# First attention: row maxima from pairs of 64-row products, and the keys' low halves on VectorE

### What is the reference?

```python
h = layernorm(x)
c_q, c_kv = h @ w_down_q.T, h @ w_down_kv.T           # 64 wide
q, k, v = up-projections of c_q, c_kv, c_kv           # 16 heads x 64
q, k = rope(q), rope(k)
attn = softmax(einsum('bhqd,bhkd->bhqk', q, k) / 8)   # 2048 x 2048 per head
out = einsum('bhqk,bhkd->bhqd', attn, v) @ w_out.T + x
```

### What does the change do?

A row maximum no longer takes the product of a 128-row query tile with both halves of a key chunk. It takes the high halves alone, in 64 rows, and two such products are issued together: one on rows 0 to 63 with the keys' copy `kb`, one on rows 64 to 127 with `ka`, into two neighbouring banks. A pair waits until both banks are free, and stands where the first of its two maxima stood. The maxima wait for the keys' high halves only; the scores wait for the low halves. The low halves of the rotated keys are subtracted by VectorE at a place of its own in its order, those of the queries still by Pool. The semaphore for low halves is split by kind.

```diff
--- before.py
+++ after.py
@@ -307,7 +307,7 @@
             g, end = NCH * h + c, KPAIR * (NCH * h + c + 1) + LAG
             for kind in "kq":
                 plan += [(rope_at(kind, h, c), "rope", (kind, h, c, part)) for part in range(2)]
-            plan += [(KPAIR * g - 12.5 + n / 2, "max", (g, n)) for n in range(NCH * QT)]
+            plan += [(KPAIR * g - 12.5 + n // 2, "max", (g, n)) for n in range(NCH * QT)]
             plan += [(KPAIR * g - 3.5, "shift", g), (end, "norm", g)]
             plan += [(end + 1.5, "turn", g), (end + 3, "out", g)] if h % 2 else []
         plan += [(STEPS * h - 15 + 2 * i, "v", (h, i)) for i in range(2)]
@@ -344,9 +344,9 @@
         scores = [ps(f"scores{i}", [P, CH], F32) for i in range(SCORES)]
         acc = [ps(f"acc{i}", [P, CH], F32) for i in range(2)]
         aux = [ps(f"aux{i}", [P, CH], F32) for i in range(AUX)]
-        (aux_full, aux_free, rope_turned, hi_ready, lo_ready, shift_ready, scores_ready, probs_ready, low_ready,
+        (aux_full, aux_free, rope_turned, hi_ready, shift_ready, scores_ready, probs_ready, low_ready,
          probs_used, inv_ready, norm_ready, v_own, weight_high, weight_ready, xa_full, x_ready) = (
-            sem(n) for n in ("aux_full", "aux_free", "rope_turned", "hi_ready", "lo_ready", "shift_ready",
+            sem(n) for n in ("aux_full", "aux_free", "rope_turned", "hi_ready", "shift_ready",
                              "scores_ready", "probs_ready", "low_ready", "probs_used",
                              "inv_ready", "norm_ready", "v_own", "weight_high",
                              "weight_ready", "xa_full", "x_ready"))
@@ -357,6 +357,8 @@
         unit_no = {w: n for n, w in enumerate(banked)}
         ropes = [arg[:3] for kind, arg in banked if kind == "rope" and arg[3] == 0]
         rope_no = {r: n for n, r in enumerate(ropes)}
+        of_kind = {r: n for kind in "qk" for n, r in enumerate(r for r in ropes if r[0] == kind)}
+        lo_ready = {kind: sem(f"{kind}_lo_ready") for kind in "qk"}
 
         def chunk(kind, h, c):
 
@@ -366,13 +368,12 @@
         with nc.Block() as block:
             @block.gpsimd
             def _(pool):
-                def rope_low(r):
+                def query_low(r):
                     kind, h, c = ropes[r]
                     a, b, cols = chunk(kind, h, c)
-                    dst = a if kind == "k" else b
                     pool.wait_ge(hi_ready, r + 1)
-                    pool.tensor_tensor(dst[0:LAT0, cols], roped[r % ROPED][0:LAT0, :], a[0:LAT0, cols], ALU.subtract
-                                       ).then_inc(lo_ready, 1)
+                    pool.tensor_tensor(b[0:LAT0, cols], roped[r % ROPED][0:LAT0, :], a[0:LAT0, cols], ALU.subtract
+                                       ).then_inc(lo_ready["q"], 1)
 
                 def low_half(n):
                     slot, wide = n % SLOTS, n % WIDE
@@ -392,13 +393,13 @@
                     pool.wait_ge(xa_full, 1)
                     pool.tensor_tensor(x[:], x[:], keep["xa"][:], ALU.add).then_inc(x_ready, 1)
 
-                work = [(math.floor(rope_at(*rope)) + 3.5, "rope", r) for r, rope in enumerate(ropes)]
+                work = [(math.floor(rope_at(*rope)) + 3.5, "rope", r) for r, rope in enumerate(ropes) if rope[0] == "q"]
                 work += [(n + 1, "low", n) for n in range(ALL)]
                 work += [(WEIGHTS_AT + 1.25 + i, "weight", i) for i in range(len(WEIGHTS))]
                 work += [(RESIDUAL_AT + 1.25, "residual", 0)]
                 for _, kind, n in sorted(work):
                     if kind == "rope":
-                        rope_low(n)
+                        query_low(n)
                     elif kind == "weight":
                         weight_low(n)
                     elif kind == "residual":
@@ -474,7 +475,7 @@
                         else:
                             dve.tensor_tensor(bank, bank, keep["sin"][:, cols], ALU.mult).then_inc(rope_turned, 1)
                             if r >= ROPED:
-                                dve.wait_ge(lo_ready, r - ROPED + 1)
+                                dve.wait_ge(lo_ready[ropes[r - ROPED][0]], of_kind[ropes[r - ROPED]] + 1)
                             dve.wait_ge(aux_free, unit_no["rope", (of, h, c, 0)] + 1)
                             dve.wait_ge(rope_turned, r + 1)
                             dve.tensor_tensor(roped[r % ROPED][:], bank, term[r % 2][:], ALU.add
@@ -504,6 +505,14 @@
                         rows = x[:, QT * c:QT * c + QT, :].rearrange("p t d -> p (t d)")
                         dve.tensor_tensor(rows, rows, bank, ALU.add).then_inc(aux_free, 1)
 
+                def key_low(r):
+
+                    kind, h, c = ropes[r]
+                    a, _, cols = chunk(kind, h, c)
+                    dve.wait_ge(hi_ready, r + 1)
+                    dve.tensor_tensor(a[0:LAT0, cols], roped[r % ROPED][0:LAT0, :], a[0:LAT0, cols], ALU.subtract
+                                      ).then_inc(lo_ready["k"], 1)
+
                 def negated_maxima(g):
 
                     dve.wait_ge(aux_free, unit_no["max", (g, NCH * QT - 1)] + 1)
@@ -524,9 +533,12 @@
                 dve.wait_ge(keep["rope_in"], 2 * 16)
                 work = [(at, 0, kind, arg) for at, kind, arg in units]
                 work += [(KPAIR * g - 4.9, 1, "reduce", g) for g in range(H0 * NCH)]
+                work += [(math.floor(rope_at(*rope)) + 2.9, 1, "low", r) for r, rope in enumerate(ropes) if rope[0] == "k"]
                 for _, _, kind, arg in sorted(work, key=lambda w: w[:2]):
                     if kind == "reduce":
                         negated_maxima(arg)
+                    elif kind == "low":
+                        key_low(arg)
                     elif kind == "norm":
                         normalise(arg)
                     else:
@@ -534,10 +546,28 @@
 
             @block.tensor
             def _(pe):
+                def fill_maxima(u, g, n):
+
+                    h, t, c = g // NCH, n % QT, n // QT
+                    if u + 1 >= AUX:
+                        pe.wait_ge(aux_free, u + 1 - AUX + 1)
+                    if n == 0:
+                        pe.wait_ge(hi_ready, rope_no["q", h, g % NCH] + 1)
+                    if t == 0:
+                        pe.wait_ge(hi_ready, rope_no["k", h, c] + 1)
+                    for half, keys in enumerate((kb[h % 2], ka[h % 2])):
+                        rows, queries = slice(LAT0 * half, LAT0 * half + LAT0), slice((t + half) * P, (t + half + 1) * P)
+                        pe.matmul(aux[(u + half) % AUX][:], qa[g % QRING][rows, queries],
+                                  keys[rows, c * CH:(c + 1) * CH], start=True, stop=True).then_inc(aux_full, 1)
+
                 def fill(kind, arg):
 
                     u = unit_no[kind, arg]
                     bank = aux[u % AUX][:]
+                    if kind == "max":
+                        if arg[1] % 2 == 0:
+                            fill_maxima(u, *arg)
+                        return
                     if u >= AUX:
                         pe.wait_ge(aux_free, u - AUX + 1)
                     if kind == "rope":
@@ -558,15 +588,6 @@
                             w, out = keep["wv"][:, h * DH0:(h + 1) * DH0], bank[:, t * DH0:(t + 1) * DH0]
                             pe.matmul(out, keep["ck1"][:, tok:tok + P], w, start=True, stop=False)
                             ins = pe.matmul(out, keep["ck2"][:, tok:tok + P], w, start=False, stop=True)
-                    elif kind == "max":
-                        g, n = arg
-                        h, t, c = g // NCH, n % QT, n // QT
-                        if n == 0:
-                            pe.wait_ge(hi_ready, rope_no["q", h, g % NCH] + 1)
-                        if t == 0:
-                            pe.wait_ge(lo_ready, rope_no["k", h, c] + 1)
-                        ins = pe.matmul(bank, qa[g % QRING][:, t * P:(t + 1) * P], ka[h % 2][:, c * CH:(c + 1) * CH],
-                                        start=True, stop=True)
                     elif kind == "shift":
                         pe.wait_ge(shift_ready, arg + 1)
                         for t in range(QT):
@@ -590,11 +611,13 @@
 
                     g, h, tile = n // KPAIR, n // STEPS, 2 * n + i
                     if n % KPAIR == 0 and i == 0:
-                        pe.wait_ge(lo_ready, rope_no["q", h, g % NCH] + 1)
+                        pe.wait_ge(lo_ready["q"], of_kind["q", h, g % NCH] + 1)
                         pe.wait_ge(aux_free, unit_no["shift", g] + 1)
                     if tile >= SCORES:
                         pe.wait_ge(probs_ready, tile - SCORES + 1)
                     key = 2 * (n % KPAIR) + i
+                    if g % NCH == 0 and key % QT == 0:
+                        pe.wait_ge(lo_ready["k"], of_kind["k", h, key // QT] + 1)
                     keys = slice(key * P, (key + 1) * P)
                     out = scores[tile % SCORES][:]
```

### What did one profiled run look like?

One profiled execution on the slowest core, in us unless ns is written; L12 is line 12 of the kernel. 1 busy time (PEld: TensorE's weight loads), 2 busy tenths in 40 slices (PEclk: granted clock), 3 DMA queues, 4 the chain that ended last, 5 costly groups with the idle time before them and its releaser, 6 DMA issues. The chain is left out here.

```text
span 2828.4 us, 56801 instructions
## 1 busy us (share of the span) xinstructions
PE 2149.2 (76%) x22652; PEld 1277.1 (45%) x22652; DVE 1798.1 (64%) x3458; ACT 1718.7 (61%) x3498; POOL 1825.3 (65%) x1255
## 2 busy tenths in 40 slices
PE   6999999999999999997897416545555454555587
PEld 2566666666666666665564103222222222222244
DVE  7788888888888888884796835434434343244214
ACT  4988989898988989896465304333333333333352
POOL 4999999999999999996461471444444444444400
PEclk8999999999999999998798655766667677676688
DMA  3000000000000000000001111000000000000001
GB/s 122 2 2 2 2 2 2 2 2 2 2 2 2 2 2 2 2 2 13 13 23 40 35 26 26 19 19 19 15 19 20 18 19 19 19 19 19 19 5 36
DMA packets 40769, 43.72 MB, mean 15 GB/s; under 512 B 16625, under 2 KB 28737, under 8 KB 40257
## 3 DMA queue, kind: packets, MB, share of 16 engines
q0 software_dynamic: 16384, 16.81, 3.0%
q1 hardware_dynamic: 24128, 23.35, 2.9%
HBM read 34.35 MB, written 1.57 MB: 13 GB/s over the span
## 5 line engine op out<-in xcount | busy, mean ns | idle before, releaser
L380 POOL TENSOR_TENSOR probs_lo<-probs,probs_hi 128x1024 f16<-128x1024 f32 x512 | 1076.7, 2128 | 43.4 <-ACT probs L430 42.8
L1396 POOL DMA_INDIRECT far<-key_table,placeT x512 | 491.3, 960 | 697.8 <-PE a_ctx L1624 423.3
L494 DVE TENSOR_REDUCE part_max<-aux 128x1 f32<-128x512 f32 x1024 | 677.5, 686 | 91.3 <-PE aux L568 86.8
L429 ACT ACTIVATE probs_hi<-scores 128x512 f16<-128x512 f32 x1024 | 628.1, 613 | 134.8 <-PE scores L601 117.4
L430 ACT ACTIVATE probs<-scores 128x512 f32<-128x512 f32 x1024 | 633.5, 619 | 0.0
L617 PE MATMUL acc<-v,probs_hi 128*128 128x65 f16 x4096 | 451.3, 193 | 2.3 <-POOL probs_lo L380 2.3
L619 PE MATMUL acc<-v,probs_hi 128*128 128x64 f16 x4096 | 452.3, 195 | 0.0
L621 PE MATMUL acc<-v,probs_lo 128*128 128x65 f16 x4096 | 450.8, 192 | 0.0
L617 PEld LDWEIGHTS acc<-v,probs_hi 128*128 128x128 f16 x4096 | 382.6, 96 | 82.8 <-POOL probs_lo L380 2.6
L619 PEld LDWEIGHTS acc<-v,probs_hi 128*128 128x128 f16 x4096 | 380.0, 97 | 75.4
L568 PE MATMUL aux<-k_a,q_a 128*128 128x512 f16 x1024 | 392.0, 383 | 5.5 <-DVE roped L480 2.1
(11 more groups left out here) (296 smaller groups left out, 4124.1 us busy)
## 6 DMA issues: line engine op xcount, KB each, us to landing
far<-key_table,placeT POOLq DMA_INDIRECT x512
qT<-qT SPq DMA_DIRECT2D x16, 256.0 KB
e_w<-in_e_w SPq DMA_DIRECT2D x48, 64.0 KB, 1.9
x<-in_x SPq DMA_DIRECT2D x4, 256.0 KB, 3.8
cos<-in_cos SPq DMA_DIRECT2D x1, 1024.0 KB, 7.3
sin<-in_sin SPq DMA_DIRECT2D x1, 1024.0 KB, 9.3
e_w<-in_e_w SPq DMA_DIRECT2D x2, 512.0 KB, 4.1
out<-x SPq DMA_DIRECT2D x4, 256.0 KB, 2.7
```

The source lines that it names most:

```text
L380: pool.tensor_tensor(probs_lo[:, slot], probs[:, wide], probs_hi[:, slot], ALU.subtract).then_inc(low_ready, 1)
L429: act.activation(probs_hi[:, slot, i], bank, ACT.Exp, scale=float(DH0) ** -0.5)
L494: dve.tensor_reduce(part_max[g % 2][:, n % QT, n // QT:n // QT + 1], bank, AX.X, ALU.max).then_inc(aux_free, 1)
L1396: pool.indirect_dma_start(far[m][:, i, :], None, keep["table"], bass.IndirectOffsetOnAxis(ap=placeT[t % PLACES][:, i:i + 1], axis=0)).then ...
```

### How long did it take before?

| | |
|---|---|
| time, median of 3 runs | 2823.38 us (2823.29 to 2824.76) |
| profiled execution: time, span | 2830.31 us, 2828.4 us |
| TensorE busy, share of the span | 2149.2 us, 76% |
| Pool | 1825.3 us, 65% |
| VectorE | 1798.1 us, 64% |
| ScalarE | 1718.7 us, 61% |

### What happened to the run time?

Change in run time: +3.1%.

The kernel became slower: 2911.99 us (median of 10 runs, 2896.15 to 2921.78) against 2824.07 us for the kernel before in the same comparison, a ratio of 1.0312 with a 95% interval of 1.0282 to 1.0342. That is 88 us more where 41 us less was forecast.

The account below looks back on a forecast made before the run. TensorE was taken to set the first attention's pace, Pool just behind; a step falls from 2.42 to 2.34 us. 512 x 0.08 = 41 us less, 2823 - 41 = 2782 us, range 2748 to 2826.

Parts of the forecast that it names:

- TensorE's and Pool's limits: First attention, per step: TensorE sets the 2.42 us pace, falling to about 2.25; Pool just behind, its floor becoming 2.27.
- about 0.15 to 0.2 us of the step go: First attention, TensorE: two row-maximum products per step become overlapping 64-row products, saving about 0.15 to 0.2 us per step.
- An operation that I estimate at 0.69 us: Keys' subtraction on VectorE, sized like the rotation's sum: 0.09 us per step, bringing VectorE to 2.19, about 2.26 with gaps.
- about half of the 0.15 us: Three spare banks: pairs needing two free at once and VectorE's subtraction waiting for ScalarE eat half the gain; step 2.34 us.
- ScalarE's 2.18 us per step: First attention: ScalarE's time per step, one of three engines standing at 2.18 to 2.27 us beside TensorE's 2.25.
- The strongest way to the other side: Pair doesn't overlap; TensorE waits for one more 0.69-us reduction per 8 steps: 44 us more, 2867 us; slower overall 0.19.

### Why was the prediction wrong?

It forecast 41 us less, 2782 us, from TensorE's and Pool's limits falling. The work of neither rose, and the kernel still took 88 us more, because VectorE, which has to empty the three auxiliary banks, now keeps TensorE waiting in front of them: TensorE's weight loads for the row maxima waited 125 of 1000 us for VectorE's reductions, where they had waited 2.7. That is the main cause, and it has two parts of like size. With the keys' subtraction alone moved to VectorE the kernel was 49 us slower than before, with the pairs alone 50 us. With half of each reduction's columns left out, the change was 45 us slower than the kernel before with the same left out, so about half of the loss hangs on how long VectorE takes over a bank.

- **That "about 0.15 to 0.2 us of the step go" by the two products overlapping.** The overlap is real: both 64-row products start within 0.01 us of each other. But the product ahead of the pair occupies 0.31 us instead of 0.22, and the next starts 0.32 us after the pair, so an unstalled pair costs 0.41 us on the mean against 0.43 for two full ones. The term was mis-sized about ten times: 0.02 us, 10 us in 512 steps. A kernel that issued two full products together was 7.5 us slower than the one with the pairs alone, which fits, though the intervals of the two touch. The witness was poor: eight 64-row products of the second attention took 0.42 us together, and that told that tiles overlap, and nothing of what it costs to come to them and to leave. The Trainium skill, "TensorEngine Tiling (Array Packing)", section Key Properties, says that changing the tiling mode drains TensorE. The trace agrees, with 0.1 us more on each side of the pair; how much of the 0.32 us behind the pair is a drain and how much the pair's own time, no run separates.

- **"An operation that I estimate at 0.69 us" for the keys on VectorE, after the rotation's sum.** It takes 1.72 us in the steady stretch and waits 0.50 us for ScalarE ahead of it, 2.2 us in a block of 8 steps; VectorE's busy time rose from 2.10 to 2.25 us per step, where 2.19 was forecast. With Pool idle the operation took 0.67 us. Between 300 and 1300 us every one of the 48 started while a Pool subtraction was running and ended 0.54 to 0.55 us after the end of that; with 192 of 512 columns, 0.21 to 0.22 us after. So about 1.05 us of the 1.72 is lost to Pool each time. How much of the 49 us that makes, beside the wait for ScalarE and the subtraction itself, is open, as no kernel was run in which the subtraction has no Pool operation beside it; with 192 of 512 columns, which shortened it by 0.33 us, the loss was 34 us. The rotation's sum was the wrong row to size it by, as that reads one operand from a bank that TensorE fills (in PSUM) and this reads both from the core's main buffer memory (SBUF), as Pool does. The Trainium skill, "SBUF — State Buffer", section "SBUF: two separate sides", says that a VectorE operation with two SBUF inputs and a GpSimd operation that reads SBUF hold the same port pair for a whole instruction, and the other blocks. The trace agrees: VectorE's operation ended after Pool's each time, by a distance that goes with its own columns. It was a rival that the prediction lacked.

- **That the couplings through the three spare banks would eat "about half of the 0.15 us" won.** They eat far more than the whole. The prediction priced them as a share of a gain, although the banks can cost more than was won. Before, the two maxima of a step were filled half a step apart and each needed one bank. A pair needs two of three banks at once: the weight loads wait 125 us of 1000 for them, with the pairs alone as with the whole change. With the pairs alone 169 of 393 pairs started late, each 0.06 us after VectorE's operation on the second of its two banks had ended. Two full products issued together made the kernel 57 us slower than before, so it is the pairing in the ring, not the 64 rows. VectorE's total work does not explain it either: with the pairs alone it is busy 245 of 300 us. It starves while TensorE is between its two fills and is then handed two banks at once: it waited 127 times for a maximum, 0.65 us on the mean, where before it waited 226 times, 0.30 us on the mean.

- **TensorE's and Pool's limits.** VectorE did not set the pace before: the kernel before with half of the reductions' columns left out took 2801.79 us against 2808.13. That TensorE rather than Pool set it is read from the rows (297.9 and 290.8 of 300 us busy) and was not tested. Pool's work per step fell to 2.26 us, as forecast (2.27). A lighter Pool buys nothing when the scores come late: it now waits 134 us of 1000 for ScalarE, which waits 140 us for TensorE. ScalarE's 2.18 us per step comes to 2.17 from the row it was read from, which changes nothing.

- **The strongest way to the other side** was given as no overlap and one more reduction, 0.69 us, to wait for per block of 8 steps, 44 us. There was overlap. The waiting was the right direction and too small: with the pairs alone it was 0.13 us per pair, 1.0 us per block, and the loss by the keys' subtraction came on top.

### What carries over to other kernels?

Where an in-order engine fills a short ring of banks, count how many must be free at once and how evenly the fills lie: two at a time in a ring of three cost 57 us here without any more work. A ring of four banks was not run. Before moving an elementwise operation to VectorE, look where its operands live and what Pool does meanwhile; time it by a row with the same operands. A saving from overlapped products is read from the product ahead to the product behind, not from the overlap.

### What did the runs show of the hardware?

- VectorE's subtraction of two SBUF operands took 0.67 us alone, and 1.72 us beside Pool's 2.13 us subtractions, which read SBUF as well: it ended 0.54 to 0.55 us after the Pool operation that was running when it started, in all 48 cases of the steady stretch. Beside a Pool addition of 4.53 us it took 4.3 us. The Pool subtraction that was already running kept its 2.13 us; two subtractions of the probabilities that started while VectorE's operation was unfinished, both early in the program, took 2.49 and 2.57 us.
- Two 64-row products on both halves of the array started within 0.01 us of each other, but among products of the full array the pair cost 0.09 us ahead of it and 0.32 us up to the next product, 0.41 against 0.43 us for two full ones.
